# One causal selection for two units of attention probabilities, and six probability buffers instead of five

### Which function is being tuned?

```python
def _L0_xattn_ref(x_query, x_key, x_value, attention_mask, Wq, Wk, Wv, Wo):
    ...
    scores = jnp.einsum('bhqd,bhkd->bhqk', Q, K) / jnp.sqrt(jnp.asarray(dk, (scores_dtype := Q.dtype)))
    causal = jnp.tril(jnp.ones((sq, sk), dtype=bool))
    scores = jnp.where(causal[None, None, :, :], scores, -jnp.inf)
    ...
    probs = jax.nn.softmax(scores, axis=-1)
    out = jnp.einsum('bhqk,bhkd->bhqd', probs, V)
    ...
x = x + _L0_attn_ref(_layernorm(x, axis=-1), L0_attn_w_qkv, L0_attn_w_proj, L0_attn_b_proj)
x = x + _L0_xattn_ref(_layernorm(x, axis=-1), ctx_1024, ctx_1024, mask_BxS2_if1, L0_xattn_Wq, L0_xattn_Wk, L0_xattn_Wv, L0_xattn_Wo)
x = x + _L0_ffn_ref(_layernorm(x, axis=-1), L0_ffn_w_gate, L0_ffn_w1, L0_ffn_w3, L0_ffn_w2)
```

### What does the change do?

GpSimd passes the even units of cross-attention by. At each odd unit u it waits for the exponentials of u and makes one selection over the buffers of u - 1 and u, 1024 elements in each partition, and then raises `masked` by two. The buffers of `probs` go from five to six, so that the two of a pair lie side by side. ScalarE, which waits for the products of unit u - PR before it overwrites a buffer, waits with six for those of unit u - 6.

```diff
@@ -61,7 +61,7 @@
-PR = 5
+PR = 6
@@ -1107,12 +1107,13 @@
             for n in range(FIRST, TAIL):
                 for g in range(NU):
                     u = n * NU + g
-                    if NB * NU <= u < UNITS:
+                    if NB * NU <= u < UNITS and g % 2 == 1:
 
                         pool.wait_ge(exp_done, u + 1)
-                        pool.affine_select(out=probs[:, u % PR, :], in_=probs[:, u % PR, :], compare_op=ALU.is_ge,
-                                           fill=0.0, base=0, pattern=[[0, GH], [1, P]], channel_multiplier=-1)\
-                            .then_inc(masked, 1)
+                        two = probs[:, (u - 1) % PR:(u - 1) % PR + 2, :]
+                        pool.affine_select(out=two, in_=two, compare_op=ALU.is_ge,
+                                           fill=0.0, base=0, pattern=[[0, 2], [0, GH], [1, P]], channel_multiplier=-1)\
+                            .then_inc(masked, 2)
                     if g == 0 and n >= 2:
                         inverse_std(slice(NB + n - 2, NB + n - 1), NG + n - 1)
```

### What did one profiled run look like?

The page is one execution under the profiler, slowest core; times in us unless marked ns, Lnnn a source line. Parts: engine busy times, 40 slices in busy tenths (PEclk is TensorE's granted clock), DMA queues, the critical chain, the costliest instruction groups (busy, mean ns, idle before and its releaser), DMA issues.

```text
span 199.3 us, 5113 instructions
## 1 busy us (share of the span) xinstructions
PE 181.4 (91%) x1836; PEld 150.6 (76%) x1836; DVE 146.7 (74%) x426; ACT 108.4 (54%) x232; POOL 91.2 (46%) x144
## 2 busy tenths in 40 slices
PE   5789968989999999998998588999999999999993
PEld 2489636867888887886776466888888888888882
DVE  7789758689998988998998768666547555555554
ACT  8665575777777787785666675232273322322220
POOL 7744343563222127666667674554333333444100
PEclk9999999999999999999999999999999999999998
DMA  3836787766665467864564450000000001000001
GB/s 104 232 70 142 174 190 165 142 139 149 141 150 121 97 149 163 163 146 103 122 204 160 134 187 2 0 0 3 2 3 0 0 17 35 3 0 0 0 3 53
DMA packets 32834, 18.27 MB, mean 92 GB/s; under 512 B 22738, under 2 KB 31130, under 8 KB 32810
## 3 DMA queue, kind: packets, MB, share of 16 engines
q1 hardware_dynamic: 32810, 17.95, 38.1%
HBM read 11.35 MB, written 5.77 MB: 86 GB/s over the span
## 4 chain that ended last, share of the span: by engine, by line
PE 40%; DMA 24%; DVE 19%; issue 5%; SPq 5%; POOL 4%; ACT 1%; DVEq 0%; POOLq 0%
DMA scratch<-parts_x 13%; PE bank_t L502 7%; PE bank_r L502 7%; DMA k_rows<-scratch 7%; SPq L299 4%; DMA scratch<-parts 4%; DVE neg_max L802 4%; PE bank_b L490 4%; PE bank_b L488 4%; PE bank_b L489 4%; PE bank_a L489 3%; PE bank_a L488 3%; PE bank_a L490 3%; DVE xn L794 3%; POOL rstd L1046 3%
## 5 line engine op out<-in xcount | busy, mean ns | idle before, releaser
L802 DVE TENSOR_REDUCE neg_max<-bank_a 128x4 f32<-128x512 f32 x64 | 43.3, 683 | 6.9 <-PE bank_a L420 4.3
L732 ACT ACTIVATE probs<-bank_b 128x512 f32<-128x512 f32 x64 | 37.7, 593 | 8.2 <-PE bank_b L437 7.9
L676 ACT ACTIVATE silu_sb<-bank_a 128x512 f32<-128x512 f32 x16 | 9.6, 598 | 35.0 <-PE bank_a L490 35.0
L420 PE MATMUL bank_a<-k_rows,q_rows 96*128 96x128 bf16 x256 | 24.7, 220 | 3.0 <-DMA k_rows<-scratch 2.4
L1113 POOL TENSOR_SCALAR_AFFINE_SELECT probs<-probs 128x512 f32<-128x512 f32 x32 | 20.2, 636 | 10.7 <-ACT probs L732 10.4
L437 PE MATMUL bank_b<-q_rows,k_rows 96*128 96x128 bf16 x256 | 24.5, 219 | 0.0
L420 PEld LDWEIGHTS bank_a<-k_rows,q_rows 96*128 96x128 bf16 x256 | 17.2, 98 | 7.9 <-DMA k_rows<-scratch 4.1
L1080 POOL TENSOR_SCALAR w_hi<-w_sb 128x512 fp32r<-128x512 f32 x14 | 8.6, 617 | 31.1 <-PE bank_b L490 31.0
L437 PEld LDWEIGHTS bank_b<-q_rows,k_rows 96*128 96x128 bf16 x256 | 18.4, 98 | 4.5 <-issue 0.4
L904 DVE TENSOR_TENSOR hid<-bank_a,silu_sb 128x512 f32<-128x512 f32 x16 | 11.0, 688 | 12.4 <-ACT silu_sb L676 12.4
L904 DVE TENSOR_TENSOR hid<-bank_b,silu_sb 128x512 f32<-128x512 f32 x16 | 11.0, 690 | 10.4 <-ACT silu_sb L676 10.4
(11 more groups left out here) (147 smaller groups left out, 418.2 us busy)
## 6 DMA issues: line engine op xcount, KB each, us to landing
q_rows<-scratch SPq DMA_DIRECT2D x16, 192.0 KB, 3.7
k_rows<-scratch SPq DMA_DIRECT2D x16, 192.0 KB, 3.9
w_sb<-in_L_ffn_w_dram SPq DMA_DIRECT2D x12, 256.0 KB, 3.4
scratch<-parts SPq DMA_DIRECT2D x8, 320.0 KB, 3.7
scratch<-parts_x SPq DMA_DIRECT2D x8, 320.0 KB, 4.2
q_rows<-fresh_rows SPq DMA_DIRECT2D x8, 72.0 KB
ctx_sb<-in_ctx_dram SPq DMA_DIRECT2D x1, 512.0 KB, 4.8
res<-in_x_dram SPq DMA_DIRECT2D x1, 256.0 KB, 3.9
```

Source lines behind the costliest of these rows:

```text
L420: mm = pe.matmul(bank[:, j * P:(j + 1) * P], q_rows[:, b, h, :], k_rows[:, b, h, :], start=(n < NB or j == 0), stop=(n < NB), skip_group_c ...
L676: act.activation(silu_sb[:, c, :], up_banks[c][0][:, :], ACT.Silu).then_inc(silu_done, 1)
L732: act.activation(probs[:, u % PR, :], bank_b[u % 2][:, :], ACT.Exp, scale=SCALE)\
L802: dve.tensor_reduce(neg_max[:, n % 2, g * GH:(g + 1) * GH], bank_a[u % 2][:, :].rearrange("p (h k) -> p h k", h=GH), AX.X, ALU.max, negate ...
```

### How fast was the old version?

| | before |
|---|---|
| median of 3 runs | 202.95 us (201.85 to 203.18) |
| profiled execution, its own time | 201.0 us |
| its span | 199.3 us |
| TensorE matmul (PE) busy | 181.4 us, 91% of the span |
| TensorE weight load (PEld) busy | 150.6 us, 76% |
| VectorE (DVE) busy | 146.7 us, 74% |
| ScalarE (ACT) busy | 108.4 us, 54% |
| GpSimd (POOL) busy | 91.2 us, 46% |
| the 32 selections on GpSimd | 20.2 us, from 74.9 us to 119.2 us |

### What did the forecast say?

Bounding were transfers of query and key parts until about 90 us, then a ring of VectorE, GpSimd's inverse deviation and TensorE. Terms summed to 0 to +0.5 us, so 203.1 us, range 201.6 to 204.4 us.

### Faster or slower?

Change in run time: +2.0%.

The changed kernel takes 206.75 us (median of four runs, 205.40 to 207.88) against 202.76 us: 1.020 times the time before, with a 95% interval of 1.014 to 1.025. It is slower by 4.0 us. The profiled executions differ more: 206.5 us with a span of 204.8 us, against 201.0 us and 199.3 us.

What follows compares the result with a forecast made beforehand.

Steps and rivals of the forecast that it cites:

- fewer, later selections disturb VectorE less: Rival on the ring: inverse deviation earlier by some 0.3 us in each of five steps, giving 201.5 us; no own chance.
- the selections are off the chain of waits: Chain runs through transfers until about 90 us, then VectorE, inverse deviation and TensorE; GpSimd's saving worth about nothing.
- The late mask: TensorE waits 0.2 to 0.3 us for the third unit in two or three attentions; some 0.3 us on the chain.
- The doubled selection: On GpSimd, one selection of 1024 elements was estimated at 1.2 to 1.3 us.
- The transfers: Part `lo` comes up to 0.6 us later behind a doubled selection, but its transfer is issued over 2 us after it.
- the sixth buffer: Gives nothing: ScalarE waits for all four products ahead of the second unit anyway, to copy the bank.

### Why was the prediction wrong?

**The main cause.** Forecast were 203.1 us, with a range of 201.6 to 204.4 us; measured were 206.75 us, against 202.76 us before. The main part of these 4.0 us comes from this: certain VectorE instructions that meet a selection of GpSimd are held until it ends, and the change made the single selection longer, 1.10 instead of 0.64 us. Two such instructions stand on the ring of VectorE, GpSimd's inverse deviation and TensorE that sets the pace from about 80 us on: the normalised row (L794) and the second of the two instructions that split the row maxima into a high and a low part (L811). The normalised row went from 0.65 to 1.1 us and the second split from 0.56 to 1.07 us, and a step of the ring, which is one attention, from about 5.9 to 7.0 us. One of these long steps, 7.07 against 5.81 us, lies wholly at TensorE's full clock. With the pair made by two selections of 512 elements, under the same waits and with the same late release, the steps went back to 5.97 us and the kernel to 203.50 us. With the long selection kept but started only after the two VectorE instructions had passed, the kernel took 202.29 us beside 202.13 us for the kernel before.

Which VectorE instructions are held is seen in the rows too. The maxima (L802), which read a bank of PSUM, take 0.68 us under a selection or alone, and the statistics (L790), which read one SBUF tensor, 0.29 us either way; the normalised row, the two instructions of the split and one operation on the gates (L889) are among the held ones. The Trainium skill describes such a hold in "SBUF — State Buffer", section "SBUF: two separate sides": the port pair is "an exclusive lock, not a bandwidth split", taken for the whole instruction, and it concerns a VectorE operation in a two-port mode or with two SBUF inputs. The traces agree in that the held ones end 0.02 to 0.08 us after the selection in the changed kernel. The same section gives the pair to whichever of the two starts first, and there one row differs: a normalised row recorded as starting 0.05 us ahead of the selection (94.69 against 94.74) was held all the same.

**The step that failed.** The prediction said that what is added is only a wait of TensorE for the mask of the third of an attention's four units, which is now ready only with the fourth's. It put no price on longer holds of VectorE, and it counted the effect on VectorE as a possible gain ("fewer, later selections disturb VectorE less"). It took the sum of GpSimd's busy time for the disturbance. What counts is the length of the one instruction that is met, and whether the meeting happens on the ring. The rows of the kernel before showed it: the split took 0.56 us where a selection began 0.11 us ahead of it, and 0.17 us otherwise; the normalised row 0.65 us against 0.34 us. Since a hold lasts as long as the selection, the 0.46 us by which the selection grew (1.10 - 0.64) are added to each hold: 0.9 us in each step where both meet, against a forecast of 0 to 0.5 us for the whole kernel. Measured were 1.26 and 0.96 us in the two steps in which both were held.

**That the selections are off the chain of waits.** Right as a reading, and misleading. The chain of the changed kernel doesn't show them either. They act through the duration of VectorE's instructions, which the chain books on VectorE.

**The late mask.** Forecast were 0.2 to 0.3 us of waiting in two or three attentions, taken in by TensorE's idle time in all but the last, where some 0.3 us were to stand on the chain. In the changed kernel the products lost 0.12 us (1.18 instead of 1.06 us) at 98 us. With two short selections released late they lost 0.19 us, and the step stayed at 5.97 us against 5.98 us. In the last attention, at full clock, the same kernel's products took 1.34 us instead of 1.06, and there its chain of waits does run through the selection. So this part of the prediction held, with 0.28 us for the forecast 0.3.

**The doubled selection.** Its time was estimated at 1.2 to 1.3 us and measured at 1.10 us. GpSimd saved 2.7 us in all, and nothing came of it, as forecast.

**The transfers and the sixth buffer.** Up to the step at 76 us the two traces don't differ (75.90 and 75.86 us for the same inverse deviation), which is where the selections begin. After it TensorE's longest wait for a transfer is 0.9 us (at 91 us) in place of 0.8 us, so the later `lo` part cost nothing of note. The kernel of 202.29 us has six buffers too, so the sixth buffer costs nothing of note.

With six idle matmuls put into the same waits the clock stayed at 1.00, the holds remained, and the steps took 6.9 us. From the inverse deviation at 76 us to that at 128 us that kernel was 0.4 us faster than the changed one, although its idle matmuls cost it 0.66 us in the last attention. So the falls of the clock follow from the waits and add about 1.1 us of the 5.5 us by which the traces differ. This is an estimate from one trace each.

**The last attention.** Its step went from 6.39 to 7.52 us. The inverse deviation at its end starts 2.93 to 2.95 us after the end of the gate operation L889, in the kernel before, the changed one, the one with two short selections and the one with the long selection moved, so what lies ahead of that end decides. In the changed kernel 0.93 us are lost before ScalarE's exponentials for the gates (L670) start, mainly by products at the lower clock (1.90 instead of 1.06 us), and 0.18 us in the gate operations, one of which (L889) is held for 0.99 us instead of 0.19, while another (L888) is no longer held. With two short selections, at full clock, the late mask costs 0.28 us and the held gate operation 0.39 us, and the step takes 7.08 us. With the long selection moved away from the normalised row and the split it takes 7.78 us: the products wait 0.41 us for the mask, the clock falls (0.54 from 117 to 120 us), and L889 takes 1.01 us. This is one reason why the freed kernels, whose middle steps are as short as before or shorter, end no faster than the kernel before.

**What stays open.** In the kernel with two short selections the steps from 8 to 11 (76 to 95 us) take 18.96 us together against 17.43 us. No run isolated this. The parts of the last attention are read from one trace of each kernel, and no run changed them one by one.

### What carries over to other kernels?

Before instructions of GpSimd are merged, look in the timeline for VectorE instructions that take longer when they start under them (here some of those between SBUF tensors, and none that read PSUM): their duration under GpSimd minus their duration alone is a price that grows with the length of the single instruction, and it is booked on VectorE. GpSimd work that isn't urgent can be made to wait until VectorE's step on the ring is done; here two such waits turned a kernel that was 2.0% slower than before into one whose time can't be told from it (ratio 1.001, 0.997 to 1.005). Look above all for the case in which one GpSimd result lets VectorE go while GpSimd's next instruction is ready too, since the two can then meet in step after step.

### What did the runs show of the hardware?

- One selection of 1024 elements takes 1.10 us, and two of 512 back to back 1.23 us: one start saved is worth 0.13 us.
- A held VectorE instruction of the ring ends 0.02 to 0.09 us after the selection that held it, whatever its own length (0.17 or 0.34 us). It gets in between two selections that follow each other at once: under a pair of 1.23 us it took 0.65 us.
- One hold brings about the next. With the second split freed alone, the normalised row fell from 1.1 to 0.34 us by itself in three steps: it started 0.35 us ahead of the selection (99.55 and 99.90 us), which was still waiting for exponentials. Eight idle matmuls on TensorE from step 10 on had the same effect (204.39 us), with no change to GpSimd or VectorE.
